# Adjacency layers taken as (adj x) W, with biases by matmul and another order of the products in a step

### What is the reference?

```python
x = x + L0_gnn(layernorm(x), adj)         # attention weights over the nodes times v
x = x + L0_ffn(layernorm(x))              # dense mixture of 8 experts
x = x + L1_gnn(layernorm(x), adj)         # three adjacency layers, this change
x = x + L1_ffn(layernorm(x), experts)     # routed mixture, top 2 of 8

def L0_ffn(x):                            # W_exp: 8 x 256 x 256
    g = softmax(x @ W_gate + b_gate) - sigmoid(x @ W_thr + b_thr) * 0.25
    w = where(g >= 0, g, 0); w = w / sum(w)
    return einsum('etf,te->tf', einsum('td,edf->etf', x, W_exp) + b_exp[:, None, :], w)

def gcn_layer(x, adj, W, b):              # W: 256 x 256, adj: 128 x 128 of each graph
    return einsum('bnm,bmh->bnh', adj, einsum('bnf,fh->bnh', x, W)) + b

def L1_gnn(x, adj):
    x = relu(gcn_layer(x, adj, W1, b1))
    x = relu(gcn_layer(x, adj, W2, b2))
    return gcn_layer(x, adj, W3, b3)
```

### What does the change do?

The three adjacency layers are computed as (adj x) W in place of adj (x W). The aggregation now comes first and gives the turned rows that the product with the weights needs, so the second normalised array is no longer turned (`turn_b` goes). The biases b1 and b2 enter the support product as a matmul of ones with split bias rows; one relu writes the hidden rows, and the split moves from the hidden rows to the aggregated rows (`hi_agg`, `low_agg`, `split_agg`). The gate weights are written three times at a distance of 32 columns, turned, and split, so that the expert bias becomes one fp32r matmul; the bias enters `combine` at the fourth expert. The order of the work in a step changes on every engine, and bank 7 takes all aggregations while the supports go to banks 1, 6 and 6. Some preparation of bias rows is added ahead of the loop, and the tail of the loop follows the same new order; the tail, the constants and the loads are left out here.

```diff
+        gw3 = [t[:, 0:3 * QUAD].rearrange("p (r c) -> p r c", c=QUAD)[:, :, 0:E] for t in gw]
...
@@ -535,12 +551,12 @@
                 norm_rstd(pool, LNA, "a", n)
             phase_end(pool, 2)
 
-            def split_hidden(l, g):
-
-                pool.wait_ge(sem(f"hid{l}_ready"), g.n + 1)
-                wait_from(pool, sem(f"sup{l + 1}_done"), g.n)
-                nc.gpsimd.tensor_tensor(hid_lo[l][:, :], hid[l][:, :], hid_hi[l][:, :].bitcast(F32),
-                                        ALU.subtract).then_inc(sem(f"hid{l}_split"), 1)
+            def split_agg(l, g):
+
+                pool.wait_ge(sem(f"aT{l}_kept"), g.n + 1)
+                wait_from(pool, sem(f"sup{l}_done"), g.n)
+                nc.gpsimd.tensor_tensor(aT_lo[l][:, :], aT[l][:, :], aT_hi[l][:, :].bitcast(F32),
+                                        ALU.subtract).then_inc(sem(f"aT{l}_split"), 1)
 
             def attend(g):
 
@@ -563,15 +579,15 @@
                     add_b3(g.plus(-1))
                 if nx2:
                     attend(g.plus(2))
-                if b2:
-                    split_hidden(1, g.plus(-2))
                 if routed is not None:
                     (scatter if g.par else route)(routed)
-                if b1:
-                    split_hidden(0, g.plus(-1))
+                if b2:
+                    split_agg(2, g.plus(-2))
                 if nx2:
                     norm_rstd(pool, LNA, "c", g.n + 2)
                 norm_rstd(pool, LNB, "d", g.n)
+                if b1:
+                    split_agg(1, g.plus(-1))
 
             def route(c):
 
...
             pairs_of_graphs(act, both, 4, HIGH_FROM)
+            act.wait_ge(sem("bias_in"), 16 * 7)
+            act.wait_ge(sem("rows_zeroed"), 6)
+            for q in range(3):
+                rows = slice(q * QUAD, q * QUAD + E)
+                nc.scalar.copy((bexp3 if q < 2 else bexp_hi)[rows, :], bexp_raw[rows, :]).then_inc(
+                    sem("bias_hi"), 1)
+            for q, t in enumerate((brow, brow_hi)):
+                rows = slice(q * QUAD, q * QUAD + 1)
+                nc.scalar.copy(t[rows, :], brow_raw[rows, :]).then_inc(sem("bias_hi"), 1)
...
                 act.wait_ge(sem("bexp_done"), g.n + 1)
-                wait_from(act, sem("combined"), (g.n - 1) * 9 + 2)
+                wait_from(act, sem("combined"), (g.n - 1) * 9 + 4)
                 nc.scalar.copy(bias_sb[:, :], bank[2][:, D:2 * D]).then_inc(sem("bias_kept"), 1)
 
-            def keep_sup(l, g):
+            def hi_agg(l, g, keep=True):
+                act.wait_ge(sem(f"agg{l}_done"), g.n + 1)
+                wait_from(act, sem(f"sup{l}_done"), g.n)
+                high = nc.scalar.copy(aT_hi[l][:, :], bank[7][:, 0:D])
+                if not keep:
+                    high.then_inc(sem("aT0_hi"), 1)
+                else:
+                    wait_from(act, sem(f"aT{l}_split"), g.n)
+                    nc.scalar.copy(aT[l][:, :], bank[7][:, 0:D]).then_inc(sem(f"aT{l}_kept"), 1)
+
+            def relu(l, g):
+
                 act.wait_ge(sem(f"sup{l}_done"), g.n + 1)
-                wait_from(act, sem("x3_summed" if l == 2 else f"agg{l}_done"), g.n)
-                nc.scalar.copy(sup[l][:, :], bank[6][:, 0:D]).then_inc(sem(f"sup{l}_kept"), 1)
-
-            def relu(l, g):
-
-                act.wait_ge(sem(f"agg{l}_done"), g.n + 1)
-                wait_from(act, sem(f"hid{l}_split"), g.n)
-                wait_from(act, sem(f"sup{l + 1}_done"), g.n)
-                for dst in (hid_hi[l], hid[l]):
-                    for c in range(KD):
-                        last = nc.scalar.activation(dst[:, c * P:(c + 1) * P], bank[7][:, c * P:(c + 1) * P],
-                                                    ACT.Relu, bias=b12[:, l * KD + c:l * KD + c + 1])
-                last.then_inc(sem(f"hid{l}_ready"), 1)
+                wait_from(act, sem(f"agg{l + 1}_done"), g.n)
+                nc.scalar.activation(hid[l][:, :], bank[SUPPORT_BANK[l]][:, 0:D], ACT.Relu).then_inc(sem(f"hid{l}_ready"), 1)
 
             def hi_a(g):
                 act.wait_ge(sem("c_turned"), g.n + 1)
                 wait_from(act, sem("experts_done"), 4 * (g.n - 1))
                 nc.scalar.copy(xT_hi[g.par][:, :], bank[0][:, 0:D]).then_inc(sem("c_hi"), 1)
 
-            def hi_b(g):
-                act.wait_ge(sem("d_turned"), g.n + 1)
-                wait_from(act, sem("sup0_done"), g.n)
-                nc.scalar.copy(yT_hi[:, :], bank[1][:, 0:D]).then_inc(sem("d_hi"), 1)
-
             def keep_gwT(g):
                 act.wait_ge(sem("gw_turned"), g.n + 1)
-                nc.scalar.copy(gwT[:, :], bank[2][0:E, P:2 * P]).then_inc(sem("gwT_kept"), 1)
+                wait_from(act, sem("bexp_done"), g.n)
+                nc.scalar.copy(gwT[:, :], bank[2][:, P:2 * P]).then_inc(sem("gwT_hi"), 1)
 
             def step(g, nxt=True, nx2=True, b1=True, b2=True):
                 one, two = g.plus(-1), g.plus(-2)
@@ -787,23 +809,19 @@
                     scale_v(g.plus(2))
                 keep_bias(g)
                 if b2:
-                    keep_sup(1, two)
+                    relu(1, two)
                 if nxt:
                     hi_a(g.plus(1))
                 if b1:
-                    hi_b(one)
+                    hi_agg(0, one, keep=False)
                 if b2:
-                    relu(1, two)
-                if b1:
-                    keep_sup(0, one)
+                    hi_agg(2, two)
                 if nxt:
                     gate_exp(g.plus(1))
                 if b1:
                     relu(0, one)
-                if b2:
-                    keep_sup(2, two)
-
-            act.wait_ge(sem("bias_in"), 64)
+                    hi_agg(1, one)
+
...
@@ -1055,11 +1079,17 @@
                 nc.vector.tensor_tensor(xT_lo[g.par][:, :], bank[0][:, 0:D], xT_hi[g.par][:, :].bitcast(F32),
                                         ALU.subtract).then_inc(sem("c_split"), 1)
 
-            def low_b(g):
-                dve.wait_ge(sem("d_hi"), g.n + 1)
+            def low_agg(g):
+                dve.wait_ge(sem("aT0_hi"), g.n + 1)
                 wait_from(dve, sem("sup0_done"), g.n)
-                nc.vector.tensor_tensor(yT_lo[:, :], bank[1][:, 0:D], yT_hi[:, :].bitcast(F32),
-                                        ALU.subtract).then_inc(sem("d_split"), 1)
+                nc.vector.tensor_tensor(aT_lo[0][:, :], bank[7][:, 0:D], aT_hi[0][:, :].bitcast(F32),
+                                        ALU.subtract).then_inc(sem("aT0_split"), 1)
+
+            def low_gw(g):
+                rows = slice(QUAD, QUAD + E)
+                dve.wait_ge(sem("gwT_hi"), g.n + 1)
+                nc.vector.tensor_tensor(gwT[rows, :], bank[2][rows, P:2 * P], gwT[rows, :].bitcast(F32),
+                                        ALU.subtract).then_inc(sem("gwT_split"), 1)
 
...
                 dve.wait_ge(sem("gate_step"), g.n * 4 + 4)
                 wait_from(dve, sem("combined"), (g.n - 1) * 9)
                 wait_from(dve, sem("gw_turned"), g.n - 1)
-                nc.vector.tensor_scalar(gw[g.par][:, :], gsel[:, 0:E], gri[:, 0:1], None, ALU.mult).then_inc(
-                    sem("gw_ready"), 1)
-
-            def combine(g, c):
+                nc.vector.tensor_scalar(gw3[g.par], gsel[:, 0:E].unsqueeze(1).broadcast_to([P, 3, E]), gri[:, 0:1],
+                                        None, ALU.mult).then_inc(sem("gw_ready"), 1)
+
+            def combine(g, c, between=None):
 
                 dve.wait_ge(sem("experts_done"), g.n * 4 + (c + 1))
                 if c == 0:
                     dve.wait_ge(sem("gw_ready"), g.n + 1)
-                    dve.wait_ge(sem("bias_kept"), g.n + 1)
                     wait_from(dve, sem("combined"), g.n * 9)
-                for h, (dst, start) in enumerate(((even, x1[g.par]), (odd, bias_sb))):
+                for h in range(2):
                     e = 2 * c + h
-                    if c > 0:
-                        dve.wait_ge(sem("combined"), g.n * 9 + (e - 1))
+                    dst = odd if e in (3, 5, 7) else even
+                    start = {0: x1[g.par], 3: bias_sb}.get(e, dst)
+                    if e == 3:
+                        dve.wait_ge(sem("bias_kept"), g.n + 1)
+                    elif e > 0:
+                        dve.wait_ge(sem("combined"), g.n * 9 + (e if e < 3 else e - 1))
                     nc.vector.scalar_tensor_tensor(
                         out=dst[:, :], in0=bank[EXPERT_BANK[c]][:, h * D:(h + 1) * D], scalar=gw[g.par][:, e:e + 1],
-                        in1=(dst if c > 0 else start)[:, :], op0=ALU.mult, op1=ALU.add).then_inc(
-                        sem("combined"), 1)
+                        in1=start[:, :], op0=ALU.mult, op1=ALU.add).then_inc(sem("combined"), 1)
+                    if e == 0 and between is not None:
+                        between()
...
                 norm_stats(dve, x2[g.par][:, :], LNB, "d", g.n)
 
             def norm_b(g):
```

(205 more changed lines are left out.)

14 lines of the change are left out of this document (5 added, 9 removed).

### What does the profiler show before the change?

How to read it: one execution, slowest core, us unless ns; L and a number is a source line. 1 busy time by engine, 2 the same in 40 slices (tenths; PEclk the granted TensorE clock), 3 DMA queues, 4 the chain that set the end, 5 groups by cost and what they waited for, 6 DMA issues and landing times.

```text
span 1261.4 us, 28274 instructions
## 1 busy us (share of the span) xinstructions
PE 1143.0 (91%) x7059; PEld 964.9 (76%) x7059; DVE 893.3 (71%) x2518; ACT 672.8 (53%) x1949; POOL 634.9 (50%) x960
## 2 busy tenths in 40 slices
PE   4999978999999999999999999999689999999810
PEld 3667756888888888888888888888589999999810
DVE  5777766777777778777777777777457767777512
ACT  2666642555555555555555555554647677767500
POOL 3443322443444555555555553443346777767445
PEclk8999998999999999999999999999889999999965
DMA  6444320000000111111111110001356666677435
GB/s 161 126 127 144 112 58 13 25 22 21 25 25 25 42 37 46 42 46 42 42 37 46 42 46 25 25 25 39 100 171 209 208 213 207 208 226 218 136 119 156
DMA packets 103676, 114.61 MB, mean 91 GB/s; under 512 B 13592, under 2 KB 94944, under 8 KB 103648
## 3 DMA queue, kind: packets, MB, share of 16 engines
q1 hardware_dynamic: 99808, 103.80, 26.9%
q0 software_dynamic: 3840, 10.49, 2.7%
HBM read 87.51 MB, written 26.74 MB: 91 GB/s over the span
## 4 chain that ended last, share of the span: by engine, by line
PE 68%; DVE 9%; DMA 6%; issue 6%; ACT 5%; POOL 4%; POOLq 1%; SPq 1%; ACTq 0%; DVEq 0%
PE bank L86 18%; PE bank L88 16%; PE bank L87 16%; PE bank L1406 5%; DMA routed_y<-my 4%; PE bank L1375 3%; DVE wsplit L1203 3%; DVE wsplit L1195 2%; PE bank L1414 2%; PE bank L1300 2%; ACT hf L852 1%; POOL fy L652 1%; PE bank L1329 1%; PE bank L1337 1%; PE bank L1348 1%
## 5 line engine op out<-in xcount | busy, mean ns | idle before, releaser
L542 POOL TENSOR_TENSOR hid_lo<-hid,hid_hi 128x256 fp32r<-128x256 f32 x128 | 94.1, 735 | 265.5 <-ACT hid L763 263.6
L86 PE MATMUL bank<-wsplit,xT_lo 128*128 128x512 f32 x512 | 223.8, 437 | 0.0
L88 PE MATMUL bank<-wsplit,xT_hi 128*128 128x512 f32 x512 | 202.4, 395 | 0.0
L87 PE MATMUL bank<-wsplit,xT_hi 128*128 128x512 f32 x512 | 202.1, 395 | 0.0
L623 POOL TENSOR_TENSOR h_lo<-hf,h_hi 128x512 fp32r<-128x512 f32 x92 | 160.2, 1771 | 37.5 <-ACT hf L852 37.5
L86 PE MATMUL bank<-mT_hi,wsplit 128*128 128x256 f32 x368 | 105.3, 286 | 11.1 <-DVE wsplit L1195 9.9
L320 POOL TENSOR_SCALAR veps<-mv 128x1 f32<-128x1 f32 x151 | 33.5, 222 | 162.0 <-DVE mv L314 154.8
L86 PE MATMUL bank<-wsplit,h_lo 128*128 128x256 f32 x368 | 107.1, 291 | 7.9 <-DVE wsplit L1203 7.8
L754 ACT COPY sup<-bank 128x256 f32<-128x256 f32 x192 | 72.8, 379 | 77.2 <-PE bank L88 77.2
L88 PEld LDWEIGHTS bank<-wsplit,xT_hi 128*128 128x128 f32 x512 | 96.8, 189 | 21.7
L86 PEld LDWEIGHTS bank<-wsplit,xT_lo 128*128 128x128 f32 x512 | 97.5, 190 | 14.8 <-issue 0.7
(11 more groups left out here) (187 smaller groups left out, 3401.1 us busy)
## 6 DMA issues: line engine op xcount, KB each, us to landing
wraw<-in_L_ffn_w_dram SPq DMA_DIRECT2D x46, 1024.0 KB, 5.7
xa<-in_x_dram SPq DMA_DIRECT2D x64, 128.0 KB, 2.1
xin<-in_x_dram SPq DMA_DIRECT2D x64, 128.0 KB, 2.1
out_dram<-xo SPq DMA_DIRECT2D x64, 128.0 KB, 1.7
routed_x<-zeros SPq DMA_DIRECT2D x46, 128.0 KB, 1.8
mx<-routed_x SPq DMA_DIRECT2D x23, 256.0 KB, 2.7
routed_y<-my SPq DMA_DIRECT2D x23, 256.0 KB, 5.9
adjin<-in_adj_dram SPq DMA_DIRECT2D x64, 64.0 KB, 1.8
```

Source lines behind the costliest of these rows:

```text
L86: pe.matmul(out, lhs_lo, rhs_hi, start=first, stop=False)
L87: pe.matmul(out, lhs_hi, rhs_lo, start=False, stop=False)
L88: return pe.matmul(out, lhs_hi, rhs_hi, start=False, stop=last)
L542: nc.gpsimd.tensor_tensor(hid_lo[l][:, :], hid[l][:, :], hid_hi[l][:, :].bitcast(F32), ALU.subtract).then_inc(sem(f"hid{l}_split"), 1)
```

### How fast was the old version?

| what | value |
|---|---|
| median of 3 runs | 1260.24 us (1259.44 to 1261.98) |
| profiled execution, its own time | 1263.04 us |
| span of its trace | 1261.4 us |
| mean granted TensorE clock, share of full speed | 0.957 |
| TensorE busy in 300 to 700 us (second loop) | 400.00 of 400 us, granted clock 1.00 |
| VectorE, ScalarE, GpSimd busy in the same stretch | 313.21, 210.12, 205.86 us |

### Did it help?

The kernel now needs 3.8% more time.

The changed kernel takes 1308.7 us, median of 4 runs (1307.61 to 1309.55), against 1259.84 us before, now the median of 4 runs: ratio 1.0376, 95% interval 1.0363 to 1.0388. It is slower by 48.9 us, 5.7 us above the forecast of 1303 and inside its range.

What follows compares the result with a forecast made beforehand. It took a loop through VectorE and GpSimd (11.6 us), with a second behind it (11.2 us), to replace TensorE's 10.83 us step as limit; 62 steps add 25 to 48 us, giving 1285 to 1308, likeliest 1303 us, range 1262 to 1320.

Steps and rivals of the forecast that it cites:

- TensorE's own work falls by about 0.5 us in a step, to 10.3 us: Middle loop: bias product shrinks 0.62 to about 0.12 us, two transposes (about 0.24) go, two products of about 0.12 come.
- the loop takes 11.6 us: Gate through VectorE and GpSimd's later split to support product, 7.5 us, then 4.1 us to next gate; TensorE waits 1.4.
- The second loop: Gate to VectorE's last addition 6.0 us, gate-weight split 0.3, then 4.9 to the next gate: 11.2 us.
- The sum: Middle loop: 0.4 to 0.8 us more per step; 62 steps add 25 to 48 us, ending at 1285 to 1308.
- a few us: Start and tail, outside the middle loop's steps: said to change by a few us at most.
- The strongest way to the other side: Chains overlap better than the rows add up, so TensorE stays the limit: 1227 us; faster overall given 0.20.

### Why was the prediction right?

The change made the kernel slower because the split operands of two products came too late: the step was no longer limited by TensorE's work but by two loops that run from the gate product through VectorE, and in one of them GpSimd, back to TensorE. The kernel went from 1259.8 to 1308.7 us. With the place of one operation moved forward on GpSimd and of one on VectorE, and all of the new arithmetic kept, it took 1267.4 us; so the two orders are 41 of the 49 us.

- **TensorE's own work falls by about 0.5 us in a step, to 10.3 us: held.** The float32 bias product of 0.62 us became one of 0.12 us where nothing waits, two transposes went, two bias products of 0.12 us came. In the kernel with GpSimd's order alone put back, where only the wait for the gate weights is left, TensorE needs 10.3 us from one bias product to the point where the next could start, against 10.83 us in a step before.
- **GpSimd splits the aggregated rows, an operand of the support product, only behind the second norm's reciprocal root, so the loop takes 11.6 us: held.** The forecast put the split's end 7.5 us after the gate; in the step read from the trace it ended 7.4 us after it, and that step took 11.53 us (mean 11.47). With the other loop shortened, by VectorE's split of the gate weights moved ahead of its last addition, the mean step stayed at 11.47 us.
- **The second loop, through VectorE's split of the gate weights behind the last addition, takes 11.2 us: held.** With GpSimd's order alone put back the mean step was 11.23 us and the kernel 1292.3 us. In the changed kernel this loop is the one that shows: TensorE is recorded as idle for 28.3 of 400 us in front of the bias product, for the gate weights. But to shorten it alone gives nothing (1308.4 us), as what is gained before the bias product is then waited for at the support product, for GpSimd.
- **The sum: 0.4 to 0.8 us in each of 62 steps, likeliest 1303 us: held, with terms that offset each other.** The step grew by 0.66 us, and over the 63 steps between the first and the last bias product that is 41.5 us, against the 43 us that 1303 stands for. The longer loop's 11.6 us would have made it 0.77 us a step and 1308 us; for the 0.69 us that it took, the forecast gives no reason, so that the upper end of its sum meets the measured time is luck. The traces differ by another 3.4 us ahead of the first bias product, where the forecast had allowed "a few us" and put none of it in the sum, and the traced execution of the kernel before was 3.2 us above its median. These two are what the forecast of 1303 lacks.
- **The strongest way to the other side, 1227 us with TensorE still the limit: it did not come, and was further off than it was told.** Even with both waits cut (GpSimd's split moved forward, and the gate weights split right behind VectorE's merge) the kernel took 1265.8 us, and the mean step was 10.80 us and not 10.3. By the waits that are left a third loop stands there: the support product waits for VectorE's last addition to read bank 6, and in every second step the first aggregation waits for the second normalised array. In these steps a normalisation that starts together with an addition of GpSimd takes 0.88 and not 0.41 us, and the step 11.07 and not 10.67 us. With the last addition cut to 16 columns the kernel took 1258.7 us, with the two layer-bias products left out 1253.2 us, so work of both engines counts; how much each sets, and whether it is one loop or two of nearly the same length, stays open. The forecast had looked at the two longest loops and taken what is under them for TensorE's work alone.

The Trainium skill, in "TensorE: Matmul & The Clock Gate", section "Architectural detail: the array is 16× 32×32, not 1× 128×128", says that the queues of VectorE and ScalarE are strictly first in, first out, as GpSimd's is for each of its cores, while TensorE's can pull weight loads ahead. The traces agree as far as they show it: in one step of the changed kernel ScalarE's copy that the split of the gate weights reads was done at 506.13 us, and the split, 0.28 us of work, started at 507.31, right behind an addition of 0.42 us that it has nothing to do with, and was 1.0 us late for TensorE.

### What carries over to other kernels?

Where engines run lists in program order, the work of the busiest engine is a floor, and the step is set by the longest loop of waits that leads from an operation back to itself one step later. So add up, from the rows of one step, the time from a product to the operand that it needs in the next step, along each engine's list, before you take time off the busiest engine. Where two such loops are nearly equal, shortening one can give little (16.4 and 0.3 us here) and shortening both much (41.3 us), so test them one by one and together.

### What did the runs show of the hardware?

- A wait in front of a matmul costs more than the gap. Over 35 steps 0.38 us passed from the start of the product before the support product to its start and 0.22 us on to the next start where it waited, and 0.24 and 0.12 us where it did not: 0.24 us for a gap that looks like 0.14. The bias product shows the same: 0.22 us to the next start where it waited for the gate weights, 0.12 us where it did not.
- VectorE's normalisation of 128x256 took 0.40 to 0.46 us or 0.59 to 0.94 us, in all eight kernels between 300 and 700 us, and which of the two went by when GpSimd's addition or subtraction of 128x256 ran. Each of the slow ones ended 0.14 to 0.16 us after an operation of GpSimd that ran when the normalisation started or began less than 0.1 us later. Where GpSimd's operation ended within about 0.3 us of that start, or began about 0.2 us or more after it, the normalisation was not slowed, though the two overlapped. Rows of the timeline of the kernel after, a slowed one and one that is not:

```profile
508.02 0.73 DVE L336 TENSOR_SCALAR xn<-x,mv,rstd 128x256 f32<-128x256 f32 x1
509.07 0.43 DVE L336 TENSOR_SCALAR xn<-x,mvb,rstdb 128x256 f32<-128x256 f32 x1
...
507.86 0.74 POOL L558 TENSOR_TENSOR aT_lo<-aT,aT_hi 128x256 fp32r<-128x256 f32 x1
508.55 0.80 POOL L572 TENSOR_TENSOR x2b<-x,b_all 128x256 f32<-128x256 f32 x1
```

The Trainium skill, in "Advanced Engine Details and Errata", section "Mode Summary", says that VectorE's second port to the on-chip memory is shared with GpSimd, so that GpSimd and VectorE's two-port modes interfere with or block each other. The trace agrees in these numbers where GpSimd's operation came first; which mode the normalisation ran in is not shown.
